# Causal attention with values stationary: outputs that come turned, and reciprocals spread by products

### What is the reference?

```python
q = jnp.einsum('bsc,hcd->bhsd', xn, wq)
k = jnp.einsum('btc,hcd->bhtd', yn, wk)
v = jnp.einsum('btc,hcd->bhtd', yn, wv)
a = jax.nn.softmax(jnp.einsum('bhsd,bhtd->bhst', q, k) * D ** (-0.5), axis=-1)
if causal:
    mask = (jnp.arange(t)[None, :] > jnp.arange(s)[:, None]).astype(a.dtype)
    a = a * mask
o = jnp.einsum('bhst,bhtd->bhsd', a, v)
o = o.transpose(0, 2, 1, 3).reshape(x.shape[0], x.shape[1], H * D)
x_out = x + o @ li1_w + li1_b
```

### What does the change do?

In the causal attention alone (`A.upright`):

- The values are copied from PSUM to SBUF once, in 32 bits, and not split. They are the stationary operand, 128 keys x 32 columns for a head; the masked exponentials, 32 bits too, are streamed, 128 columns for a head. Four heads write to four quarters of the partitions of one bank, so that the output comes with features on the partitions and queries in the columns, as the output product wants it. The 32-bit transposes go.
- The sums of the exponentials come from products of their own: 32-bit constants (`fourths`) are stationary, and the unmasked exponentials are streamed; sixteen products fill a tile of 128 x 128.
- VectorE takes the reciprocal of that tile and splits it in two 16-bit parts; 32 products with a broadcast column of the identity spread it over 128 x 512, and VectorE multiplies the outputs with it, from PSUM.
- GpSimd masks one 32-bit tile for each half batch instead of two 16-bit ones, and takes the low half of the scaled outputs. VectorE no longer takes the low halves of exponentials, values and outputs.
- The output product of a batch comes one iteration earlier (`behind` is 4).

```diff
+        def sums(b):
+            bank = take(name, "sum", b)
+            sem.wait_ge(K.fourths_set, 1)
+            for r in range(4):
+                n, at = 2 * b + r // 2, 4 * S * (r % 2)
+                sem.wait_ge(K.exp_done, A.half0 + n + 1)
+                for i in range(4):
+                    ins = pe.matmul(bank[32 * i:32 * i + 32, 0:S], A.fourths[0:L, r, :],
+                                    A.PF[n % 4][0:L, at + S * i:at + S * i + S], start=r == 0, stop=r == 3,
+                                    skip_group_check=True)
+            filled(ins, name, "sum", b)
+        def turned(b):
+            bank = take(name, "o", b, 0)
+            for a, _ in A.value_parts():
+                sem.wait_ge(*K.emptied_at((name, "v", b, a)))
+            for c in range(4):
+                n, at = 2 * b + c // 2, 4 * S * (c % 2)
+                sem.wait_ge(K.p_masked, n + 1)
+                for i in range(4):
+                    ins = pe.matmul(bank[32 * i:32 * i + 32, S * c:S * c + S], A.Vs[b % 3][0:L, 4 * c + i, :],
+                                    A.PM[n % 4][0:L, at + S * i:at + S * i + S], start=True, stop=True)
+            filled(ins, name, "o", b, 0)
+        def spread(b):
+            bank = take(name, "scale", b)
+            sem.wait_ge(*K.emptied_at((name, "sum", b)))
+            for r in range(4):
+                for part in range(2):
+                    for i in range(4):
+                        row = 32 * i + r
+                        ins = pe.matmul(bank[32 * i:32 * i + 32, S * r:S * r + S],
+                                        K.ident_bf[:, row:row + 1].broadcast_to([128, 32]), A.RS[b % 2][part],
+                                        start=part == 0, stop=part == 1, skip_group_check=True)
+            filled(ins, name, "scale", b)
...
-            if b >= 5:
-                out_project(b - 5)
+            if b >= A.behind:
+                out_project(b - A.behind)
+            if A.upright and 0 <= b - 3 < B:
+                sums(b - 3)
...
-                outputs(b - 3)
+                (turned if A.upright else outputs)(b - 3)
             if b < B:
                 row_maxima(b, (2, 3))
-            if b >= 4:
+            if A.upright and 0 <= b - 3 < B:
+                spread(b - 3)
+            if not A.upright and b >= 4:
                 turn_outputs(b - 4)
...
-        def exponentials_lo(b, half):
-            n = 2 * b + half
-            sem.wait_ge(K.exp_done, A.half0 + n + 1)
-            dve.tensor_tensor(A.PL[n % 4][0:L], A.PF[n % 4][0:L, :].rearrange("p (h q) -> p h q", h=8), A.PH[n % 4][0:L],
-                              ALU.subtract).then_inc(K.p_split, 1)
+        def sums(b):
+            key, (high, low) = (name, "sum", b), A.RS[b % 2]
+            sem.wait_ge(K.filled, K.fill[key])
+            if b >= 2:
+                sem.wait_ge(K.filled, K.fill[name, "scale", b - 2])
+            chained(dve.reciprocal(A.RF[b % 2], bank_of(key)[:, 0:S]))
+            empty(dve.tensor_tensor(low, A.RF[b % 2], high, ALU.subtract), key)
+        def turned(b):
+            key = (name, "scale", b)
+            sem.wait_ge(K.filled, K.fill[key])
+            sem.wait_ge(*K.emptied_at((name, "o", b, 0)))
+            if b >= 2:
+                sem.wait_ge(K.filled, K.fill[name, "out", b - 2])
+                sem.wait_ge(K.outputs_split, b - 1)
+            empty(dve.tensor_tensor(A.OF[b % 2], A.ON[b % 2], bank_of(key), ALU.mult), key)
```

More of the change, by code:

```diff
@@ L254, in __init__ @@
         self.p_masked, self.w_split, self.shifted = sem("p_masked"), sem("w_split"), sem("shifted")
+        self.fourths_set, self.outputs_split = sem("fourths_set"), sem("outputs_split")
         self.steps_ready = sem("steps_ready")
@@ L362, in __init__ @@
     def __init__(self, K, name, number, hd, residual, gain=None, bias=None, keys_from_x=False, bo=None, context=None,
-                 prepare=None, late=None, affine0=0):
+                 prepare=None, late=None, affine0=0, splits=0):
         self.affine0 = affine0
@@ L381, in __init__ @@
                     .rearrange("p (h t n) -> p h t n", h=2, t=tiles) for s in range(2)]
+        self.upright = keys_from_x
+        self.behind = 4 if self.upright else 5
         n_hi, n_lo = H * (hd + 1) // 2, H * hd // 2
@@ L402, in __init__ @@
         self.heads_at_once = {32: 8, 64: 4}[hd]
+        if self.upright:
+            n = H * hd
+            self.Vs = [K.carve(V_AT + n * s, n).rearrange("p (h d) -> p h d", h=H) for s in range(3)]
+            self.PM = [K.carve(at, PF_N) for at in (PM_AT, PM_AT + PF_N, PL_AT, PL_AT + PF_N)]
+            self.ON = [K.carve(ON_AT + ON_N * s, n) for s in range(2)]
+            scaled = [K.carve(ON_AT + ON_N * s + n, n) for s in range(2)]
+            self.OF = scaled
+            self.OTs = [(upper(v), K.carve(OT_AT + n // 2 * s, n // 2, BF16)) for s, v in enumerate(scaled)]
+            self.RF = [K.carve(OT_AT + n + 192 * s, 128) for s in range(2)]
+            self.RS = [(upper(v), K.carve(OT_AT + n + 192 * s + 128, 64, BF16)) for s, v in enumerate(self.RF)]
+            self.fourths = K.carve(OT_AT + n + 384, 128).rearrange("p (r n) -> p r n", r=4)
         self.jobs = [("q", t) for t in range(tiles)] + [("k", t) for t in range(tiles)]
@@ L407, in __init__ @@
         self.early = 0 if keys_from_x else tiles // 2
-        self.half0 = 2 * B * number
+        self.half0, self.split0 = 2 * B * number, 2 * B * splits
+        self.ones0 = 3 * (splits - 1)
     def affine_of(self, g, keys):
@@ L436, in output_parts @@
     def output_parts(self):
-        return list(range(0, H, self.heads_at_once))
+        return [0] if self.upright else list(range(0, H, self.heads_at_once))
     def turned_parts(self):
@@ L458, with __init__ @@
     KEYS, QUERIES = (128, 96), (0, 64)
-    def __init__(self, K, name, number, order, residual, bq=None, bk=None, bv=None, bo=None, late=None):
+    def __init__(self, K, name, number, order, residual, bq=None, bk=None, bv=None, bo=None, late=None, splits=0):
         self.name, self.number, self.order, self.residual, self.late = name, number, order, residual, late
@@ L809, in outputs @@
                     n, sh = 2 * b + slot // 8, slot % 8
-                    sem.wait_ge(K.p_split, A.half0 + n + 1)
-                    if A.keys_from_x:
-                        sem.wait_ge(K.p_masked, n + 1)
+                    sem.wait_ge(K.p_split, A.split0 + n + 1)
                     hi, lo = A.PH[n % 4][0:L, sh, :], A.PL[n % 4][0:L, sh, :]
                     v = [V[part][0:L, slot, :] for part in range(2)]
[L815 to L824, removed]
@@ L825, in outputs @@
-                filled(ins, name, "o", b, a)
+                    pe.matmul(O[:, h, :], hi, v[0], start=True, stop=False, skip_group_check=True)
+                    pe.matmul(O[:, h, 0:hd], hi, v[1], start=False, stop=False, skip_group_check=True)
+                    pe.matmul(O[:, h, :], lo, v[0], start=False, stop=False, skip_group_check=True)
+                    ins = pe.matmul(O[:, h, 0:hd], lo, v[1], start=False, stop=True, skip_group_check=True)
+                filled(ins, name, "o", b, a)
@@ L838, in out_project @@
             bank = take(name, "out", b)
-            for a, _ in A.turned_parts():
-                sem.wait_ge(*K.emptied_at((name, "t", b, a)))
+            if A.upright:
+                sem.wait_ge(K.outputs_split, b + 1)
+            else:
+                for a, _ in A.turned_parts():
+                    sem.wait_ge(*K.emptied_at((name, "t", b, a)))
             terms = []
@@ L843, in out_project @@
                 wc = slice(128 * c, 128 * c + 128)
-                terms += [(A.OT[:, 0, c, :], A.ow[0][:, wc]), (A.OT[:, 1, c, :], A.ow[0][:, wc]),
-                          (A.OT[:, 0, c, :], A.ow[1][:, wc])]
+                high, low = (v[:, wc] for v in A.OTs[b % 2]) if A.upright else (A.OT[:, 0, c, :], A.OT[:, 1, c, :])
+                terms += [(high, A.ow[0][:, wc]), (low, A.ow[0][:, wc]), (high, A.ow[1][:, wc])]
             if A.bo is not None:
@@ L887, in attention @@
                 tokens_turned_for(A.next, 0)
-        out_project(B - 1)
+        if not A.upright:
+            out_project(B - 1)
         end()
@@ L1420, in values @@
                 v = bank_of(key)[0:A.L, 0:n].rearrange("p (h d) -> p h d", d=hd)
-                sem.wait_ge(K.ones_set, 3 * (A.number - 1) + s + 1)
                 if b >= 3:
                     sem.wait_ge(K.filled, K.fill[name, "o", b - 3, A.output_parts()[-1]])
+                if A.upright:
+                    sem.wait_ge(K.filled, K.fill[key])
+                    act.activation(A.Vs[s][0:A.L, a // hd:(a + n) // hd, :], v,
+                                   ACT.Copy).then_inc(K.emptied[K.turn[key] % 4], 1)
+                    continue
+                sem.wait_ge(K.ones_set, A.ones0 + s + 1)
                 copy_hi(A.Vs[s][0][0:A.L, a // hd:(a + n) // hd, 0:hd], v, key)
@@ L1444, in turn_maxima @@
```

(63 more changed lines are left out.)

3 lines of the change are left out of this document (removed).

### What did one profiled run look like?

How to read it: one execution, slowest core, us unless ns; L and a number is a source line. 1 busy time by engine, 2 the same in 40 slices (tenths; PEclk the granted TensorE clock), 3 DMA queues, 4 the chain that set the end, 5 groups by cost and what they waited for, 6 DMA issues and landing times.

```text
span 1319.1 us, 37723 instructions
## 1 busy us (share of the span) xinstructions
PE 991.1 (75%) x15011; PEld 745.4 (57%) x15068; DVE 898.5 (68%) x2420; ACT 726.1 (55%) x1479; POOL 618.7 (47%) x575
## 2 busy tenths in 40 slices
PE   3788577889999565588895758998569976776774
PEld 2555465646778344266674526775457854555663
DVE  4667645787878797699995568876644466766432
ACT  5776454766655544556543566647445675674321
POOL 2565714444456334184553246571460546657132
PEclk9788688989999876779986877998779985887887
DMA  3331132210000101000001000000032212110122
GB/s 99 89 87 37 61 77 70 71 37 27 27 27 19 39 11 42 22 18 11 3 4 41 1 1 3 3 4 1 21 99 80 64 36 70 42 33 29 56 77 75
DMA packets 59721, 53.24 MB, mean 40 GB/s; under 512 B 10590, under 2 KB 47966, under 8 KB 59358
## 3 DMA queue, kind: packets, MB, share of 16 engines
q1 hardware_dynamic: 53777, 41.62, 10.9%
q0 software_dynamic: 4096, 8.40, 2.1%
q10 hardware_dynamic: 1679, 0.81, 0.2%
HBM read 33.90 MB, written 16.25 MB: 38 GB/s over the span
## 4 chain that ended last, share of the span: by engine, by line
PE 43%; DVE 29%; ACT 10%; issue 7%; POOL 6%; DMA 3%; POOLq 1%; ACTq 0%; DVEq 0%; SPq 0%
PE psum L671 16%; PE psum L1174 6%; DVE area L1831 6%; PE psum L1192 5%; POOL sorted_in L2746 3%; PE psum L834 3%; PE psum L794 2%; DVE stats L1812 2%; DVE area L1988 2%; ACT area L1261 2%; DVE negm L1967 2%; DVE area L1974 2%; PE psum L678 1%; DVE area L2088 1%; ACT xn L1285 1%
## 5 line engine op out<-in xcount | busy, mean ns | idle before, releaser
L1261 ACT ACTIVATE area<-psum 128x512 bf16<-128x512 f32 (+4 forms) x278 | 144.8, 541 | 194.0 <-PE psum L834 125.4
L1831 DVE TENSOR_TENSOR area<-psum,area 128x512 bf16<-128x512 f32 (+3 forms) x270 | 159.4, 620 | 51.2 <-ACT area L1261 49.9
L2616 POOL TENSOR_TENSOR area<-area 77x1024 bf16<-77x1024 f32 x64 | 120.0, 1892 | 62.9 <-ACT area L1435 62.9
L2472 DVE TENSOR_TENSOR area<-area 128x512 bf16<-128x512 f32 x106 | 73.2, 693 | 96.2 <-ACT area L1729 68.3
L1174 PE MATMUL psum<-xT_hi,moe 128*128 128x128 bf16 x848 | 109.6, 226 | 9.3 <-DVE xT_lo L1831 4.5
L2572 POOL TENSOR_TENSOR moe<-stage,moe 128x512 bf16<-128x512 f32 x47 | 55.1, 1173 | 122.0 <-ACT moe L1256 122.0
L1435 ACT ACTIVATE area<-psum 77x1024 f32<-77x1024 f32 (+1 forms) x96 | 92.8, 1017 | 25.5 <-PE psum L794 25.5
L1192 PE MATMUL psum<-moe,area 128*128 x1272 | 103.8, 221 | 0.9 <-DVE area L2481 0.9
L2624 POOL TENSOR_SCALAR_AFFINE_SELECT area<-area 128x1024 bf16<-128x1024 bf16 x64 | 75.4, 1198 | 56.8 <-DVE area L1974 51.3
L1967 DVE TENSOR_REDUCE negm<-psum 128x4 bf16<-128x308 f32 (+1 forms) x192 | 95.2, 538 | 2.9 <-PE psum L764 2.9
L2565 POOL TENSOR_SCALAR rstd<-moments 128x4 f32<-128x4 f32 (+1 forms) x49 | 13.8, 281 | 174.7 <-DVE moments L1816 174.5
(11 more groups left out here) (246 smaller groups left out, 3009.7 us busy)
## 6 DMA issues: line engine op xcount, KB each, us to landing
area<-sorted_in SPq DMA_DIRECT2D x22, 256.0 KB, 3.8
sorted_out<-area SPq DMA_DIRECT2D x22, 256.0 KB
stage<-in_w_L0m SPq DMA_DIRECT2D x16, 256.0 KB, 2.8
stage<-in_w_L2m SPq DMA_DIRECT2D x16, 256.0 KB, 2.8
stage<-in_w_L3m SPq DMA_DIRECT2D x16, 256.0 KB, 2.7
sorted_in<-area SPq DMA_DIRECT2D x2, 1472.0 KB, 7.2
stage<-in_w_L2a SPq DMA_DIRECT2D x8, 320.0 KB, 3.2
stage<-in_w_L1x SPq DMA_DIRECT2D x6, 320.0 KB, 3.2
```

The lines of the kernel that those rows point to most:

```text
L1261: ins = act.activation(out, bank, ACT.Copy)
L1831: ins = dve.tensor_tensor(out, bank, high, ALU.subtract)
L2472: dve.tensor_tensor(R.HL[u], R.HF[u], upper(R.HF[u]), ALU.subtract).then_inc(K.tile_split, tiles.one())
L2616: pool.tensor_tensor(A.PL[n % 4][0:A.L], A.PF[n % 4][0:A.L, :].rearrange("p (h q) -> p h q", h=8), A.PH[n % 4][0:A.L], ALU.subtract).then_ ...
```

### What were the times without the change?

| what | value |
|---|---|
| time, median of 3 runs | 1321.38 us (1318.04 to 1323.78) |
| the profiled execution's own time, and its span | 1320.81 us, 1319.1 us |
| busy over the span: TensorE, VectorE, ScalarE, GpSimd | 991.1 (75%), 898.5 (68%), 726.1 (55%), 618.7 (47%) us |
| granted TensorE clock, mean | 0.845 of full speed |
| masks of the causal attention, first and last start | 558.4 and 702.9 us |

### What was predicted before the run?

VectorE was taken to bound the causal stage before, TensorE after: about 7.6 us a batch, 7.8 with waits, against about 9.0; 1.2 us times 16 batches is 19 us off, giving 1302 us, range 1280 to 1338.

### Did it help?

Change in run time: -1.2%.

The kernel after takes 1307.24 us (median of 4 runs, 1305.25 to 1309.75), beside 1322.58 us for the kernel before (median of 4 runs). The ratio is 0.9883, with a 95% interval of 0.9857 to 0.9909: 15.3 us off. In the profiled executions the layer that holds this attention, from its table load to that of the next layer, shrinks from 191.6 us (521.66 to 713.27) to 172.8 us (523.10 to 695.88). So 18.8 us were won in the stage.

What follows compares the result with a forecast made beforehand.

Steps and rivals of the forecast that it cites:

- VectorE sets the pace of the stage: Causal stage before the change: VectorE busy 38.15 of 40 us, TensorE 36.69; a batch takes about 9.0 us.
- VectorE's sum: VectorE's work per batch in the causal stage: losses minus gains, net about -3.3 us, to under 6 us.
- 32-bit products overlap between column quarters: TensorE's new products: if they overlap like 16-bit ones, eight sets cost 1.7 us and the spreading about 0.6.
- The way to slower named in the prediction: TensorE without column-quarter overlap: 6.8 us plus up to 2, about 13.8 a batch, about 1395 us; chance of slower 0.22.
- TensorE's time a batch: TensorE in the causal stage: products and transposes lost, new products gained, 8.3 us a batch becomes about 7.6.
- TensorE bounds the stage afterwards: Causal stage after the change: with VectorE under 6 us a batch, TensorE at about 7.6 us is the bound.
- waits in the longer chain: Added to TensorE's about 7.6 us a batch in the causal stage, giving about 7.8 us.
- The gain of the rest: Gain over the causal stage's batches: 1.2 us times 16 batches, 19 us off.
- GpSimd stays below the bound: GpSimd in the causal stage: two masks instead of four, plus a subtraction, so it does not limit the stage.

### Why was the prediction right, and where two of its terms were wrong?

The forecast was 1302 us, 19 us less than before, and the kernel took 1307.24, 15.3 us less. The main cause of the gain is VectorE's relief: with VectorE's two subtractions of 1024 columns per batch cut to 8 in the kernel before, and TensorE's products left as they were, the time fell from 1325.04 to 1304.49 us; with two subtractions of that size put back into a variant of the new kernel that took 1286.26 us, the time was 1325.61 us, as before the change. That the number came out so near was luck in part: two terms were put too low, a loss and a gain, and they nearly cancel.

- **That VectorE sets the pace of the stage** was right. It was busy 38 of 40 us before and 31 to 33 of 40 after, while queries and keys are projected; the exponentials of successive batches came every 8.86 us before and every 7.80 after, against 9.0 and 7.8 in the forecast.
- **VectorE's sum** had the right list. Two 1.29 us subtractions, the low halves of values and turned outputs, and the small scaling went; a reciprocal of 128 columns (0.95 us measured, 1.0 worked out from those of 8 and 16 columns), a multiplication of 512 (0.68) and a small subtraction (0.33, forecast 0.2) came. Its size was 3.3 us a batch, to under 6 us. Over the stage VectorE's busy time fell from 151.9 us (540 to 714 us before) to 104.5 (540 to 697 us after), 3.0 a batch; a batch with projections still keeps it busy for 6.6 us.
- **That 32-bit products overlap between column quarters** was right, and it is what the change stands on: with the same products ordered so that neighbours share a quarter, sixteen of them took 2.46 us instead of 1.08, and the kernel 1343.78 us (one run). The way to slower named in the prediction was real, but at 1395 us it was priced too high: 32 products took 4.9 us and not 6.8, the spreading cost 0.7 us more and not 2, and a batch took 10.1 us and not 13.8. The Trainium skill, in "TensorE: Matmul & The Clock Gate", section "Why this matters for your kernels", gives 2.38 times for three outputs of 32 columns in three column groups, with 512 columns streamed. The trace agrees in direction: here four quarters with 128 columns streamed gave 2.46 / 1.08 = 2.3 times in 32 bits and 1.36 / 0.63 = 2.2 in 16, against an order in series that still overlapped a little.
- **TensorE's time a batch** was forecast to go from 8.3 to 7.6 us (the terms as written add up to 7.4), and in batches with projections it did, from 8.3 to 7.6. The new 32-bit products were put at 1.7 us for sums and outputs, at 0.21 for a product. They were busy for 2.3 us a batch, which counts modelled ends and stretches at the lower clock; at the full clock what stands behind sixteen of them starts 0.90 us after the first (647.68 and 648.58 us), 1.8 for both. The price of 0.21 was right by luck: the row of 27.0 us for 128 counts passes, two for each of 64 products, and some ran at the lower clock (eight passes took 2.05 us at 463.49 us, clock 0.50, and 1.16 at 468.86, clock 1.00). At the full clock a pass starts every 0.11 us, so a product takes 0.22.
- **That TensorE bounds the stage afterwards** was right only while queries and keys are projected (30.33 of 31.48 us in four batches). Behind that, and in the drain, a closed chain does: output product, sums, reciprocal, row maxima, scaling, GpSimd's low half, next output product, 7.06 us a turn. The change moves the output product of a batch one iteration earlier. The prediction did not look at this move by itself; it allowed 0.2 us a batch for "waits in the longer chain". With that move alone undone, the kernel took 1286.26 us, 21 us less: batches without projections came every 6.39 us, the drain from the last exponentials to the next layer shrank from 22.6 to 12.9 us, and a wait of 3.27 us at the first output product, with the clock at 0.52 behind it, went, which gave 5.0 us. Within the layer of the profiled executions the difference is 16.0 us. This is the step that failed: a term of about 3 us (0.2 times 16) that measured 16 to 21.
- **The gain of the rest** was too small by about the same amount: without the early output product the change gives 36 to 39 us (1286.26 against 1322.58 and 1325.04), twice the forecast. The forecast counted 16 batches at 1.2 us and put the drain at nothing. Measured without the early output product, batches came every 7.25 us instead of 8.86, 24 us in 15 steps, and the drain took 12.9 us instead of 23.0, 10 us more.
- **That GpSimd stays below the bound** was right by busy time (18 to 21 of 40 us) and beside the point: its 1.04 us subtraction stands in the closed chain, and TensorE waited for it 3.27 us at the first output product, 0.63 us in each batch without projections, and 4.53, 2.00 and 2.00 us in the drain.

What stays open: how much of the drain's shortening is the shorter wait and how much the clock. From 673 to 696 us of the kernel after the granted clock was 0.75, and output products took 1.46 instead of 0.83 us behind a wait of 4.53 us; with the output product later it was 1.00 over the drain. Nor was it measured how much of VectorE's relief in the kernel before is its own time and how much the earlier start of the masks; that the put-back load, which no mask waits for, took back the whole gain speaks for the time.

### What carries over to other kernels?

Before you trust a sum of busy times, follow one item through all engines and look whether a step that is moved earlier closes a ring in an in-order queue: the product that waits for the last step of one batch must not stand ahead of the first step of the next. An engine far below its limit (GpSimd here) can still be a link of that ring, and the drain of the pipeline can pay most (here 9.7 of 16.0 us). Products with a stationary operand of 32 columns were worth their number here only because neighbours in the queue go to different column quarters.

### What did the runs show of the hardware that was not expected?

- A 32-bit product with 32 stationary columns and 128 streamed ones is recorded as two passes; sixteen such products, in four quarters side by side, took 1.08 us, in series 2.46.
- GpSimd's mask of 1024 columns takes the same time in 32 bits as in 16: 1.09 us each (1091 ns in the kernel after, a median of 1093 in the kernel before). Two 32-bit masks in place of four 16-bit ones halve its work.
- A subtraction of 1024 columns on VectorE of the same shape and types lasted 1.29 us on average in the kernel before and 1.48 to 1.56 where it was put back into the new kernel, with other tiles; why was not looked into.
- A reciprocal of 128 columns took 952 ns, 7.4 ns per column, more than a multiplication of four times the columns (678 ns for 512).
